# Fused joint rows go back through DRAM in rounds, and attention's tiles wait for them one by one

**Profile.** How to read it: one execution, slowest core, us unless ns; L and a number is a source line. 1 busy time by engine, 2 the same in 40 slices (tenths; PEclk the granted TensorE clock), 3 DMA queues, 4 the chain that set the end, 5 groups by cost and what they waited for, 6 DMA issues and landing times. The chain is left out here.

```text
span 1251.8 us, 22143 instructions
## 1 busy us (share of the span) xinstructions
PE 996.1 (80%) x7285; PEld 668.0 (53%) x7285; DVE 859.2 (69%) x2850; ACT 490.2 (39%) x1142; POOL 541.0 (43%) x803
## 2 busy tenths in 40 slices
PE   8999999999999999959019951559868857966792
PEld 4666565656656656647017741436545645645561
DVE  3576877777777777754207989067777777777776
ACT  3444444444444444423007757523313322331331
POOL 2333444443435343410115645335736654573552
PEclk9999999999999999979559975665665666576655
DMA  4020201111111111000000005733543333544331
GB/s 156 1 72 10 66 22 45 34 35 52 35 47 37 45 43 25 11 20 1 16 24 1 1 1 151 260 106 98 119 130 80 93 78 118 118 108 131 65 72 45
DMA packets 74359, 80.43 MB, mean 64 GB/s; under 512 B 31108, under 2 KB 51332, under 8 KB 73732
## 3 DMA queue, kind: packets, MB, share of 16 engines
q1 hardware_dynamic: 72084, 78.06, 23.1%
q10 hardware_dynamic: 2160, 0.96, 0.3%
HBM read 59.22 MB, written 10.56 MB: 56 GB/s over the span
## 5 line engine op out<-in xcount | busy, mean ns | idle before, releaser
L400 POOL TENSOR_TENSOR zh<-z,h 128x512 f32<-128x512 f32 x64 | 96.8, 1513 | 218.3 <-ACT z L335 218.3
L1859 PE MATMUL ps<-x_near,wh 128*32 128x64 f32 x2048 | 76.9, 293 | 63.3 <-DVE x_near L1744 59.9
L539 DVE TENSOR_TENSOR n<-n,z 128x512 f32<-128x512 f32 x80 | 71.7, 896 | 51.2 <-ACT n L345 50.9
L529 DVE SCALAR_TENSOR_TENSOR n_pre<-ps,b_hh,r 128x512 f32<-128x512 f32 x80 | 59.6, 745 | 65.3 <-ACT r L333 65.3
L333 ACT ACTIVATE r<-ps,b_rz 128x512 f32<-128x512 f32 x80 | 55.0, 687 | 118.4 <-PE ps L675 118.4
L1859 PEld LDWEIGHTS ps<-x_near,wh 128*32 128x32 f32 x2048 | 48.6, 147 | 92.2 <-DVE x_near L1744 85.0
L1645 ACT ACTIVATE ps<-ps,bias 128x64 f32<-128x64 f32 x128 | 37.1, 290 | 152.5 <-PE ps L1859 152.3
L1708 POOL TENSOR_TENSOR sums<-sums,far 128x256 f32<-128x256 f32 (+7 forms) x116 | 88.0, 758 | 14.7 <-DVE sums L1802 14.7
L335 ACT ACTIVATE z<-ps,b_rz 128x512 f32<-128x512 f32 x80 | 55.0, 687 | 82.2 <-PE ps L679 82.2
L1692 POOL TENSOR_TENSOR x_near<-x_near,coefs 128x64 f32<-128x64 f32 x124 | 43.8, 353 | 95.1 <-DVE x_near L1744 54.6
L675 PE MATMUL ps<-agg_sb,w_both 128*128 128x512 f32 x160 | 83.0, 600 | 0.0
(11 more groups left out here) (219 smaller groups left out, 2426.1 us busy)
## 6 DMA issues: line engine op xcount, KB each, us to landing
coefs<-near_coefs SPq DMA_DIRECT2D x16, 320.0 KB, 6.9
coefs<-near_coefs SPq DMA_DIRECT2D x16, 288.0 KB, 7.1
h_in<-in_x_fm SPq DMA_DIRECT2D x16, 256.0 KB, 3.9
x_rows<-in_x_nm SPq DMA_DIRECT2D x16, 256.0 KB, 4.0
adj<-in_adj_nm SPq DMA_DIRECT2D x16, 256.0 KB, 3.1
X<-in_x_nm SPq DMA_DIRECT2D x8, 512.0 KB, 4.4
staged<-X SPq DMA_DIRECT2D x8, 512.0 KB, 3.2
x_kept_scratch<-X SPq DMA_DIRECT2D x8, 512.0 KB, 4.4
```

The costliest lines, as they stand in the source:

```text
L400: nc.gpsimd.tensor_tensor(zh[:, s, :], z[:, s, :], src[:, s, :], ALU.mult).then_inc(zh_ready, 1)
L529: nc.vector.scalar_tensor_tensor(out=n_pre[:, s, :], in0=ps[:, HN[s], :], scalar=b_hh[:, 2:3], in1=r[:, s, :], op0=ALU.add, op1=ALU.mult). ...
L539: nc.vector.tensor_tensor(n[:, s, :], n[:, s, :], z1[:, s, :], ALU.mult).then_inc(n_scaled, 1)
L1859: one = nc.tensor.matmul(ps[rows, bank, column], wh[:, which, rows], moving, start=False, stop=True, skip_group_check=True)
```

**Starting point.**

| | us |
|---|---|
| time, median of 3 runs (lowest to highest) | 1248.81 (1246.35 to 1250.6) |
| the profiled execution, its own time | 1253.64 |
| its span in the profile | 1251.8 |

**Computes.**

```python
def _L1_gnn_ref(x, adj, W1, b1, W2, b2, fusion_w):      # acts on nodes 0 to 24 alone
    norm_w = jax.nn.softmax(fusion_w)
    fused = jnp.zeros_like(x)
    for g, idx_list in enumerate(GROUPS):
        idx = jnp.asarray(idx_list)
        x_g = x[:, idx, :]
        adj_g = adj[:, idx][:, :, idx]
        h = _graph_conv(x_g, adj_g, W1[g], b1[g])
        out_g = _graph_conv(h, adj_g, W2[g], b2[g])
        fused = fused.at[:, idx, :].add(norm_w[g] * out_g)
    return fused
def _L2_gnn_ref(h, adj, W, a, gamma, beta):
    Wh = jnp.matmul(h, W)
    s1 = jnp.einsum('bnf,f->bn', Wh, a1)
    s2 = jnp.einsum('bnf,f->bn', Wh, a2)
    e = s1[:, :, None] + s2[:, None, :]
    e = jnp.where(e > 0, e, ALPHA * e)
    e = jnp.where(adj > 0, e, NEG)
    attention = jax.nn.softmax(e, axis=2)
    h_prime = jnp.matmul(attention, Wh)
...
x = _layernorm(x + _L0_gnn_ref(...), axis=-1)
x = _layernorm(x + _L1_gnn_ref(...), axis=-1)
x = _layernorm(x + _L2_gnn_ref(...), axis=-1)
x = _layernorm(x + _L3_gnn_ref(...), axis=-1)
```

**Change tried.** Each of the four rounds now goes from x_in to a DRAM tensor joints_back by one DMA, and from there to X[0:25] by one more. The reads of the first two rounds are issued in group_convolution, those of the last two in a SyncE program that attention's block now has. Nobody waits for a read at a block's end; TensorE waits for round f (`joined[f]`) ahead of the first attention tile that holds a graph of it: rounds 0, 2, 3, 1 ahead of tiles 0, 5, 10, 15. The weights of attention are loaded by SyncE in the second pair of the first layer, and wa1 and wa2 are made in group_convolution's third and fourth iterations. VectorE takes and normalises in another order, with statistics for four rounds kept apart, and the turned rounds have four PSUM banks in place of two. x_in and norm_t are now views of x_fm, which is allocated from the start.

```diff
+FUSE_ORDER = [1, 5, 6, 7]
+def store_fused(sp, dram, x_in, f, returned):
+    q = FUSE_ORDER[f]
+    found = whole_chunks(q)
+    low, high = whole_graphs(q)
+    sp.dma_start(dram["joints_back"][low:high].rearrange("(c b) n d -> (b n) c d", c=len(found)),
+                 x_in[0:rows_of(found[0][1]), q * PER_QUAD:q * PER_QUAD + len(found), :]).then_inc(returned[f], 16)
+def take_fused(sp, dram, X, f, returned, joined):
+    low, high = whole_graphs(FUSE_ORDER[f])
+    sp.wait_ge(returned[f], 16)
+    sp.dma_start(X[0:JOINTS, low:high, :], dram["joints_back"][low:high].rearrange("b n d -> n b d")).then_inc(joined[f], 16)
 # gated_convolution, SyncE, after the load of X
+                if it == 1:
+                    for name, source in (("w_att", "L2_W"), ("w_att_t", "L2_W_t"), ("a1", "L2_a1"), ("a2", "L2_a2"),
+                                         ("gamma", "L2_gamma"), ("beta", "L2_beta")):
+                        sp.dma_start(attend[name][:], dram[source]).then_inc(attend["in"], 16)
 # group_convolution
-        U, HID, SUP, OUT, FUSED, INVERSE = 0, (1, 2), 3, 4, (5, 6), 7
+        U, HID, SUP, OUT, FUSED, INVERSE = 0, (1, 2), 3, 4, (5, 6, 0, 1), 7
             sp.wait_ge(last_normed, 1)
-            for f, q in enumerate(FUSE_ORDER):
-                sp.wait_ge(normed, f + 1)
-                for k, (_, start, count) in whole_chunks(q):
-                    for b in range(count):
-                        sp.dma_start(X[0:JOINTS, start + b, :], x_in[b * JOINTS:(b + 1) * JOINTS, q * PER_QUAD + k, :]
-                                     ).then_inc(joined, 16)
+            sp.wait_ge(normed, 1)
+            store_fused(sp, dram, x_in, 0, returned)
+            sp.wait_ge(normed, 2)
+            store_fused(sp, dram, x_in, 1, returned)
+            take_fused(sp, dram, X, 0, returned, joined)
+            sp.wait_ge(normed, 3)
+            store_fused(sp, dram, x_in, 2, returned)
+            take_fused(sp, dram, X, 1, returned, joined)
+            sp.wait_ge(normed, 4)
+            store_fused(sp, dram, x_in, 3, returned)
             sp.wait_ge(inverse_stored, 32)
-            sp.wait_ge(joined, 16 * B)
 # ScalarE
+                if i == 3:
+                    act.wait_ge(wa_done, 1)
+                    nc.scalar.copy(attend["wa1"][:], ps[:, INVERSE, P:2 * P])
+                    nc.scalar.copy(attend["wa2"][:], ps[:, INVERSE, 2 * P:3 * P]).then_inc(wa_ready, 1)
 # VectorE
-                in_order(i - 10, normalise)
                 in_order(i - 8, fuse)
-                in_order(i - 9, take)
+                if i == 9:
+                    take(0)
+                if i == 11:
+                    take(1)
+                    normalise(0)
+                    take(2)
+                    normalise(1)
+                    take(3)
+                    normalise(2)
+                    normalise(3)
 # TensorE
+                if i == 2:
+                    pe.wait_ge(attend["in"], 16 * 6)
+                    pe.wait_ge(inverse_step, 5)
+                    nc.tensor.matmul(ps[:, INVERSE, P:2 * P], attend["w_att_t"][:], attend["a1"][:], start=True, stop=True)
+                    nc.tensor.matmul(ps[:, INVERSE, 2 * P:3 * P], attend["w_att_t"][:], attend["a2"][:], start=True,
+                                     stop=True).then_inc(wa_done, 1)
 # graph_attention
+        @block.sync
+        def _(sp):
+            take_fused(sp, dram, X, 2, returned, joined)
+            take_fused(sp, dram, X, 3, returned, joined)
-            for k, dst in enumerate((w, w_t, a1, a2, gamma, beta)):
-                act.dma_start(dst[:], dram[("L2_W", "L2_W_t", "L2_a1", "L2_a2", "L2_gamma", "L2_beta")[k]]).then_inc(w_in, 16)
...
             def turn_x(t):
+                for f, q in enumerate(FUSE_ORDER):
+                    if t == (whole_graphs(q)[0] + TILE - 1) // TILE:
+                        pe.wait_ge(joined[f], 16)
 # graph_layers
+        x_fm = sb("x_fm", [P, P, B])
+            x_in = x_fm[0:CHUNK, 0:P // 2, :].rearrange("p (c h) b -> p c (h b)", h=P // B)
+            norm_t = x_fm[0:CHUNK, P // 2:, :].rearrange("p n b -> p (n b)")[:, 0:len(QUADS) * PER_QUAD * CHUNK].rearrange(
+                "p (c q) -> p c q", q=CHUNK)
```

More of the change, by code:

```diff
@@ L67, in runs, with whole_chunks, whole_graphs @@
     return found
+FUSE_ORDER = [1, 5, 6, 7]
+def whole_chunks(q):
+    return [(k, chunk) for k, chunk in enumerate(QUADS[q]) if chunk[0] == 0]
+def whole_graphs(q):
+    found = whole_chunks(q)
+    return found[0][1][1], found[-1][1][1] + found[-1][1][2]
+def store_fused(sp, dram, x_in, f, returned):
+    q = FUSE_ORDER[f]
+    found = whole_chunks(q)
+    low, high = whole_graphs(q)
[5 more added lines that the diff above has]
+    sp.dma_start(X[0:JOINTS, low:high, :], dram["joints_back"][low:high].rearrange("b n d -> n b d")).then_inc(joined[f], 16)
 def rows_of(chunk):
@@ L118, in alone, with gated_convolution @@
     eng.wait_ge(met, 1)
-def gated_convolution(nc, dram, X, adj, keep, consts, norm_t, x_in, joints, weights, node_degree, degrees_ready):
+def gated_convolution(nc, dram, X, adj, keep, consts, norm_t, x_in, joints, weights, attend, node_degree, degrees_ready):
     with nc.cleanup_on_exit(), ExitStack() as ctx:
@@ L686, in _, with group_convolution @@
             turn_back(PAIRS - 1, 1)
-def group_convolution(nc, dram, X, consts, norm_t, x_in, joints, weights, node_degree, inverse_t, inverse_stored):
+def group_convolution(nc, dram, X, consts, norm_t, x_in, joints, weights, attend, returned, joined, node_degree, inverse_t,
+                      inverse_stored):
     with ExitStack() as ctx:
@@ L711, in group_convolution @@
         fourth = sb("fourth", [P, B, len(GROUPS[4])])
-        stats = sb("stats1", [P, 2, PER_QUAD, 6])
-        mv = sb("mv1", [P, 2, PER_QUAD, 2])
-        rstd = sb("rstd1", [P, 2, PER_QUAD])
+        stats = sb("stats1", [P, 4, PER_QUAD, 6])
+        mv = sb("mv1", [P, 4, PER_QUAD, 2])
+        rstd = sb("rstd1", [P, 4, PER_QUAD])
         stats_last = sb("stats_last", [P, 2 * TILE, 6])
@@ L733, in group_convolution @@
         last_eps, last_rstd, last_normed = sem("last_var_eps"), sem("last_rstd_ready"), sem("last_normed")
-        joined = sem("joined")
+        wa_done, wa_ready = sem("wa_done"), sem("wa_ready")
         inverse_step = sem("inverse_step")
@@ L738, in group_convolution @@
         turned = sb("inverse_turned_sb", [B, P])
-        U, HID, SUP, OUT, FUSED, INVERSE = 0, (1, 2), 3, 4, (5, 6), 7
+        U, HID, SUP, OUT, FUSED, INVERSE = 0, (1, 2), 3, 4, (5, 6, 0, 1), 7
         WHOLE = [q for q, chunks in enumerate(QUADS) if chunks[0][0] == 0]
-        FUSE_ORDER = [1, 5, 6, 7]
         MIXED = 5
@@ L746, in at_row @@
             return sum(rows_of(chunk) for chunk in QUADS[q][:k])
[L748 to L754, removed]
         def in_turn(i, *stages):
@@ L845, in _ @@
                 pool.wait_ge(moments_ready, f + 1)
-                nc.gpsimd.tensor_tensor(mv[rows, f % 2, many, 1], mv[rows, f % 2, many, 1], consts["eps"][rows, many],
+                nc.gpsimd.tensor_tensor(mv[rows, f, many, 1], mv[rows, f, many, 1], consts["eps"][rows, many],
                                         ALU.add).then_inc(var_eps, 1)
                 pool.wait_ge(var_eps, f + 1)
-                if f > 1:
-                    pool.wait_ge(normed, f - 1)
-                nc.gpsimd.tensor_tensor(rstd[rows, f % 2, many], mv[rows, f % 2, many, 1], consts["minus_half"][rows, many],
+                nc.gpsimd.tensor_tensor(rstd[rows, f, many], mv[rows, f, many, 1], consts["minus_half"][rows, many],
                                         ALU.pow).then_inc(rstd_ready, 1)
@@ L937, in take @@
                 dve.wait_ge(fused_turned, f + 1)
-                nc.vector.tensor_tensor(x_in[rows, slots], x_in[rows, slots], ps[rows, FUSED[f % 2], 0:len(found) * P].rearrange(
+                nc.vector.tensor_tensor(x_in[rows, slots], x_in[rows, slots], ps[rows, FUSED[f], 0:len(found) * P].rearrange(
                     "p (c d) -> p c d", d=P), ALU.add).then_inc(summed, 1)
@@ L941, in take @@
                 for k, _ in found:
-                    one = nc.vector.bn_stats(stats[rows, f % 2, k, :], x_in[rows, q * PER_QUAD + k, :])
+                    one = nc.vector.bn_stats(stats[rows, f, k, :], x_in[rows, q * PER_QUAD + k, :])
                 one.then_inc(stats_ready, 1)
                 dve.wait_ge(stats_ready, f + 1)
-                if f > 1:
-                    dve.wait_ge(rstd_ready, f - 1)
                 for k, _ in found:
-                    one = nc.vector.bn_aggr(mv[rows, f % 2, k, :], stats[rows, f % 2, k, :])
+                    one = nc.vector.bn_aggr(mv[rows, f, k, :], stats[rows, f, k, :])
                 one.then_inc(moments_ready, 1)
@@ L956, in normalise @@
                     one = nc.vector.tensor_scalar(x_in[rows, q * PER_QUAD + k, :], x_in[rows, q * PER_QUAD + k, :],
```

(42 more changed lines are left out.)

**Predicted.** Bound by DMA issue: VectorE's end 605 plus 0.7 and about 1 gives 607; with about 2 us added, tile 0 near 609.5 instead of 651.7, 42 us saved. Predicted 1206.5 us, from 1201 to 1212.

**Outcome.** The edit saved 3.5% of the run time.

The changed kernel takes 1206.26 us (median of 4 runs, 1204.48 to 1207.92) where the kernel before took 1249.7 us beside it (4 runs, 1246.35 to 1253.48): a ratio of 0.9651, with a 95% interval of 0.962 to 0.9683, or 43.4 us less. The profiled execution took 1207.92 us, and its span is 1206.0 us against 1251.8.

The account below looks back on a forecast made before the run.

Parts of the forecast that it names:

- Nothing else runs in the gap between 609.2 and 645, so all of it lies on the path: Before attention: only SyncE's copies, 64 issues of 0.73 us each, fill the gap; tile 0 starts near 609.5 instead of 651.7.
- VectorE's end at 605 in place of 609.2: End of group_convolution: without waits for rstd between rounds, takes of 2.0 us and normalisings of 1.1 us end at 605.
- 1.7 us from VectorE's end to tile 0: End of group_convolution: 0.7 us for the last store's issue and about a microsecond for the block's end, giving 607.
- The tiles' waits hide the round trips: Attention: rounds other than round 0 have some 25 us or more to land before their tiles need them.
- The weights ahead: Attention's start: weights that held TensorE to 649.96 us load in the first layer, where SyncE idles, at no visible cost.
- "About 2 us" added to group_convolution: In group_convolution TensorE waits for VectorE's copy that ended at 559.44 and does two small products: about 2 us added.
- Round 0 "hardly holds tile 0": Attention's first tile: store and read, allowed 3 to 4 us each for 250 KB, put round 0 in X by about 606.

**Why the prediction was right.**

Predicted were 1206.5 us (1201 to 1212); measured were 1206.26 us against 1249.7 before, a ratio of 0.9651 (0.962 to 0.9683).

The saving is 43.4 us, where 42 were forecast. The main cause is that SyncE no longer issues 64 DMAs of 12.5 KB between the second layer and attention. They took 0.73 us each, 46.5 us in all, and no engine enters attention before SyncE has left the block. The issuing itself took this time, and not transfers that held it back: the first of the 64, with none in flight, took 0.78 us, and the DMA share was 0.07 while the last of them were issued. With these 64 copies put back into the changed kernel, and everything else left as changed, tile 0 started at 644.48 us in place of 606.53 and the kernel took 1244.54 us, 0.994 of the kernel before. With the four stores and four reads alone in the kernel before, and a wait for all of them, it took 1226.78 us, 0.9806 of it: 24.6 us of the gain need nothing else of the change. The rival, that the gain comes from attention's tiles waiting for their own round and not for everything, is refuted as the main cause by the first of these runs, which had those waits and kept only 6.9 us.

**"Nothing else runs in the gap between 609.2 and 645, so all of it lies on the path": right.** Tile 0 moved from 651.70 to 606.53 us, and what follows it took 600.1 us before and 599.5 after.

**VectorE's end at 605 in place of 609.2: right, by order and size.** It ended at 603.44. With VectorE's old order put back, with its waits for rstd between the rounds, it ended 5.0 us later, but tile 0 only 2.8 us later, since the last store could not be issued before 605.5 in any case.

**1.7 us from VectorE's end to tile 0 (0.7 for the last store's issue, one for the block's end): too small.** It was 3.1 us. The issue of the 4-graph round's read, just ahead of the last store, lasted from 602.24 to 605.45, and so 2.1 us passed before the store was issued at all. The prediction had no such term.

**The tiles' waits hide the round trips: right.** The prediction left the other rounds 25 us or more. No tile behind tile 0 waited for its round in the trace. With a wait for all reads before the block ends, the kernel took 1217.06 us (0.9729), and tile 0 came 9.8 us later.

**The weights ahead: right that they leave the path, without a price of their own.** The sum let tile 0 start right behind the block's end, in place of 6.0 us after it. With loads and products put back at attention's start, the changed kernel took 1215.64 us and tile 0 came 8.5 us later: the loads then ran beside the rounds' transfers, and the last landed 4.7 us after its issue in place of 1.9.

**"About 2 us" added to group_convolution: the step was right, but its price was given back.** TensorE waited for VectorE's copy and did the two products, 1.7 us as computed. But in the kernel before, the 16 matmuls of the second product of the last four chunks took 3.58 us, at a granted clock of 0.59 over the 4.2 us around them, and in the changed kernel 1.91 us at 1.00. The two cancelled, so the sum came to 42 us where the traces show tile 0 44 to 45 us earlier.

**Round 0 "hardly holds tile 0", landing in 3 to 4 us: the size was off, without harm.** The 2.1 us that it scaled up were those of two reads; the row says nothing of stores. The first store landed within 4.2 us. The read took about 5 us beside a store, so it landed about when the block ended: with SyncE relieved of one read ahead of its last store, tile 0 came only 0.3 us earlier and waited for that landing. Beside other transfers a store took up to 6.6 us.

That 1206.5 met 1206.26 to a quarter of a microsecond is partly luck. The prediction's terms (605, 0.7, 1 and 2) make 608.7 us and not the 609.5 that it wrote; the held issue (2.1 us) and the cancelled 2 us pull in opposite ways; and what follows tile 0 took between 596.7 and 601.4 us in the eight kernels profiled, with no tie to what was changed in them.

**What to carry to other kernels.**

Where a block ends with many small DMAs on one queue, count issues before bytes: 64 issues of 0.73 us held the block for 46.5 us, while with eight transfers that move the data twice SyncE was through 9.1 us after the first store, and the rest of the way was hidden behind the next block's first tiles. Waiting by tile for what a tile needs was worth 9.8 us, but only after the issues were gone; with the 64 copies in place, the three lesser parts together brought 6.9 us. A load moved out of a pause must be priced in the pause as it will be: six loads with the two products behind them took 6.0 us of a quiet pause and 8.8 us of one in which other transfers ran.

**What the runs showed of the hardware that was not expected.**

**An issue on SyncE can be held for microseconds.** A 250 KB transfer of 500 rows took 0.25 us to issue when the queue was empty, less than the 0.73 us of one copy of 12.5 KB in the run of 64, whose first took 0.78 us with nothing in flight either. Why the small copy is the slower one to issue, no run tells (it goes from SBUF to SBUF, the large one to DRAM). But with a 250 KB read and a 250 KB store in flight, both issued in the last 1.2 us, the next issue took 3.21 us, though it moved only 50 KB; with that one out of the way, the next behind it was held for 1.90 us, and both ended 4.3 to 4.4 us after the read's issue. In the two kernels with VectorE's old order the same store followed the read by 3.2 us, and the next issue took only 0.65 and 0.70 us; it too ended 4.1 to 4.2 us after the read's issue. In all of these the hold goes with the age of the earlier read, and not with the transfer that is issued. What is full until then, no run here tells.

**Transfers side by side land later, at a DMA share under 0.4.** A 250 KB store had landed 4.2 us after its issue when no large transfer ran beside it. Another, issued 0.8 us behind a 250 KB read and with one more of 50 KB behind it, had landed after 6.6 us at the latest, at a DMA share of 0.18 to 0.36 from 602.2 us on.

**A stretch of low clock went away with a part of the change that acts 30 us earlier.** The stretches from 587.8 to 592.0 us of three kernels (start and end, length, then busy time and count of TensorE, its weight loads, VectorE, ScalarE and GpSimd, granted TensorE clock, DMA share, GB/s):

The kernel with the weights at attention's start:

```profile
587.80:592.00 4.20, 4.20 (x25) 4.20 (x25) 0.55 (x1) 0.00 (x0) 0.00 (x0) 0.59 0.01 4
```

The changed kernel:

```profile
587.80:592.00 4.20, 3.34 (x28) 3.15 (x28) 1.55 (x7) 0.33 (x1) 0.00 (x0) 1.00 0.00 0
```

The changed kernel with VectorE's old order:

```profile
587.80:592.00 4.20, 3.54 (x29) 3.23 (x29) 1.66 (x7) 0.77 (x1) 0.00 (x0) 1.00 0.00 0
```

In every trace TensorE had been idle for 2.0 us just before. All three kernels without the moved products (the kernel before, the one with stores and reads alone, the one with late weights) then ran these matmuls mostly at the lower level, 1.2 GHz, for 3.4 to 3.6 us; all five with them (the changed kernel and four variants of it) ran at 2.4 GHz, 1.91 us. The two products had moved everything behind them by 1.7 us. Undoing the early weights brought the stretch back, so it hangs on that part of the change; whether on the delay, on the products themselves or on the loads was not tried.
